# A shorter warm-up of TensorE on a smaller tile of zeros, and a longer stretch by product at the end of a two-layer matmul kernel

## What was changed

The zeros are written for one chunk of `x_lo` in place of two, and the warm-up matmuls take both their operands from it. `WARM` goes from 20 to 18, with `FILL` still 3, so there are 21 warm-up matmuls for 23. `TOGETHER` goes from 3 to 4: the last 4 chunks of the last block go product by product, and `last_products` runs over 4 chunks in each of its two column halves. The number of other products does not change.

```diff
-    WARM = 20
+    WARM = 18
     FILL = 3
...
-    TOGETHER = 3
+    TOGETHER = 4
...
-            dve.memset(x_part(1, KT - 2, KT).bitcast(F32), 0.0).then_inc(zeros_ready, 1)
+            dve.memset(x_part(1, KT - 1).bitcast(F32), 0.0).then_inc(zeros_ready, 1)
...
-                mm = pe.matmul(warm[:], x_part(1, KT - 2)[:, 0:P], x_part(1, KT - 1), start=(i == 0),
+                mm = pe.matmul(warm[:], x_part(1, KT - 1)[:, 0:P], x_part(1, KT - 1), start=(i == 0),
                                stop=(i == WARM + FILL - 1))
```

## The program it belongs to

```python
# 8 sequences, weight [8, 2048, 2048], W [2048, 2048], lora_As [32, 2048, 16], lora_Bs [32, 16, 2048]
x = x + einsum('bsi,boi->bso', x, weight[itok_B_3_7])
base_out = einsum('bti,oi->bto', x, W) + b
lora_h = einsum('bti,bir->btr', x, lora_As[itok_B_0_23])
lora_out = einsum('btr,bro->bto', lora_h, lora_Bs[itok_B_0_23])
x = x + base_out + lora_out * 2.0
```

## Baseline

| | |
|---|---|
| median of 3 runs | 354.66 us (354.4 to 354.99) |
| the profiled execution | 354.0 us, span 352.2 us |
| spans of cores 0 to 7 | 351.8, 351.4, 351.0, 349.8, 351.2, 352.2, 352.2, 351.3 us |
| TensorE busy on the slowest core | 345.8 us (98%) |
| VectorE, ScalarE busy | 223.9 us (64%), 137.8 us (39%) |
| one matmul of 512 columns | 389 ns from start to end, pipelined |

### Its profile

How to read it: one execution, slowest core, us unless ns; L and a number is a source line. 1 busy time by engine, 2 the same in 40 slices (tenths; PEclk the granted TensorE clock), 3 DMA queues, 4 the chain that set the end, 5 groups by cost and what they waited for, 6 DMA issues and landing times.

```text
span 352.2 us, 4001 instructions; the slowest of 8 cores (349.8 to 352.2 us)
## 1 busy us (share of the span) xinstructions
PE 345.8 (98%) x1520; PEld 286.2 (81%) x1520; DVE 223.9 (64%) x335; ACT 137.8 (39%) x194; POOL 38.5 (11%) x39
## 2 busy tenths in 40 slices
PE   7999999999999999999999999999999999999995
PEld 6888888888888888888888888888888888888884
DVE  2554242282357777541389999986689988777452
ACT  2533323172143343321252355844427334744420
POOL 3442221212211222111000000000000000000000
PEclk9999999999999999999999999999999999999999
DMA  4889683323221314313352773734332899971056
GB/s 146 214 254 248 221 195 119 95 86 119 67 112 63 119 60 121 118 60 87 123 179 91 156 231 97 174 123 148 132 136 89 177 214 185 234 149 29 2 128 111
DMA packets 13635, 47.66 MB, mean 135 GB/s; under 512 B 1680, under 2 KB 2064, under 8 KB 13488
## 3 DMA queue, kind: packets, MB, share of 16 engines
q1 hardware_dynamic: 8832, 29.71, 33.4%
q0 software_dynamic: 4784, 17.70, 16.4%
HBM read 43.21 MB, written 4.19 MB: 135 GB/s over the span
## 4 chain that ended last, share of the span: by engine, by line
PE 98%; DVE 0%; issue 0%
PE bank L754 49%; PE bank L869 14%; PE bank L870 14%; PE bank L874 14%; PE bank L803 2%; PE bank L767 2%; PE bank L776 1%; DVE x_lo L688 0%; PE bank L855 0%; PE bank L854 0%; PE bank L853 0%; DVE c L651 0%
## 5 line engine op out<-in xcount | busy, mean ns | idle before, releaser
L754 PE MATMUL bank<-x_hi,w_hi 128*128 128x512 f32 x256 | 98.6, 389 | 0.0
L754 PE MATMUL bank<-x_lo,w_hi 128*128 128x512 f32 x256 | 98.6, 389 | 0.0
L754 PE MATMUL bank<-x_hi,w_lo 128*128 128x512 f32 x256 | 98.6, 389 | 0.0
L874 PE MATMUL bank<-w_lo,x_hi 128*128 128x512 f32 x221 | 86.0, 389 | 0.0
L870 PE MATMUL bank<-w_hi,x_lo 128*128 128x512 f32 x221 | 86.0, 389 | 0.0
L869 PE MATMUL bank<-w_hi,x_hi 128*128 128x512 f32 x221 | 86.0, 389 | 0.0
L484 ACT ACTIVATE w_hi<-w_raw 128x512 fp32r<-128x512 f32 x96 | 56.8, 628 | 61.9 <-PE bank L874 30.5
L563 DVE TENSOR_TENSOR w_lo<-w_raw,w_hi 128x1024 fp32r<-128x1024 f32 x28 | 34.2, 1223 | 61.4 <-ACT w_hi L459 61.3
L629 DVE TENSOR_TENSOR w_lo<-w_raw,w_hi 128x512 fp32r<-128x512 f32 x96 | 62.5, 685 | 16.9 <-ACT w_hi L484 16.9
L459 ACT ACTIVATE w_hi<-w_raw 128x1024 fp32r<-128x1024 f32 x28 | 29.6, 1058 | 81.1 <-PE bank L754 80.8
L754 PEld LDWEIGHTS bank<-x_hi,w_hi 128*128 128x128 f32 x256 | 48.0, 188 | 10.1
(11 more groups left out here) (56 smaller groups left out, 190.1 us busy)
## 6 DMA issues: line engine op xcount, KB each, us to landing
w_raw<-w1T SPq DMA_DIRECT2D x16, 768.0 KB, 5.2
w_raw<-w1T SPq DMA_DIRECT2D x16, 512.0 KB, 5.3
y<-c SPq DMA_DIRECT2D x15, 256.0 KB, 9.4
x_raw<-xT SPq DMA_DIRECT2D x5, 512.0 KB, 5.9
x_raw<-xT SPq DMA_DIRECT2D x4, 256.0 KB, 4.5
x_last<-xT SPq DMA_DIRECT2D x1, 512.0 KB, 5.9
w_raw<-w0T,index POOLq DMA_INDIRECT x28, 4.4
b_raw<-bias SPq DMA_DIRECT2D x1, 256.0 KB, 6.6
```

The source lines that it names most:

```text
L754: mm = pe.matmul(bank[:], w0_split[g % SLOTS0][w_part][:, place], x_part(x_low, k), start=(k == 0 and not w_part and not x_low), stop=(k = ...
L874: mm = pe.matmul(bank[:], x_hi, w_lo[:], start=False, stop=ends, skip_group_check=goes_on)
```

## On the chip

Change in run time: -0.6%.

| | median us | lowest to highest | profiled execution | spans of cores 0 to 7 |
|---|---|---|---|---|
| before | 354.66 (5 runs) | 354.4 to 354.99 | 354.0 | 351.8, 351.4, 351.0, 349.8, 351.2, 352.2, 352.2, 351.3 |
| after | 352.53 (5 runs) | 352.22 to 353.03 | 352.34 | 350.4, 350.5, 350.4, 350.4, 349.5, 350.0, 350.4, 350.5 |

The ratio is 0.994, with a 95% interval of 0.9927 to 0.9954, so the gain is 1.6 to 2.6 us. The predicted 353.85 us and its range from 353.2 us up both lie above the measured time.

A forecast was written before the change was run, and what follows sets the result against it. The prediction took TensorE to bound the kernel after its wait for the zeros. It summed 0.7 us at the start + 0.15 at the end - 0.04 for one more halved chunk = 0.8 us, giving 353.85 us, between 353.2 and 354.6.

The forecast's parts named there:

- TensorE bounds the kernel, and what starts it earlier moves the end: Whole kernel: TensorE never idles after the zeros on the slowest core, so an earlier first real matmul should move the end.
- The start, forecast at 0.7 us: Kernel start: shorter zeros and two fewer matmuls save 0.9 us of warm-up; first weights limit the gain to 0.7 us.
- The end, forecast at 0.15 us: Last tile: its first half's store goes out 0.36 us earlier and hinders the last store less, counted as 0.15 us.
- The strongest way to no gain: Kernel start: cores with late weights, 0.4 us or nothing to win, set the end at about 354.3 us; within 0.2%: 0.42.
- The earlier wait for the last load: VectorE's order: last load waited for three operands earlier; the ring of 9 split operands, 1.36 us each, should cover it.

## Review

### Why the prediction was right in direction and wrong in size

The forecast was a gain of 0.8 us: 0.7 us at the start, 0.15 us at the end, 0.04 us lost to one more chunk cut in halves. The gain was 2.13 us (354.66 to 352.53 us). The main cause of the miss is the end: **doing the last 4 chunks product by product in place of 3, with nothing else changed, took the kernel from 354.03 to 352.93 us, 1.1 us, and the tail (from the start of a core's last addition to the end of its span) from 4.05 to 3.13 us in the mean of the eight cores.** It spreads the last stores over more time. The start brought about as much as forecast.

1. **TensorE bounds the kernel, and what starts it earlier moves the end: right.** From the first real matmul to the last addition the slowest core took 337.86 us before and 338.12 us after. The gain is at the two ends of the span; 0.26 us were given back between them.

2. **The start, forecast at 0.7 us: about right.** The zeros took 0.48 us in place of 0.91 and the warm-up started at 1.46 us in place of 1.99, 0.53 us where 0.45 was expected. The forecast said that the gather, and not the warm-up, would then set the start, and in one profile it does: on all eight cores the real work begins 0.75 us after the gather's landing, where it was up to 1.67 us. In a second profile of the changed kernel four cores still began 0.79 to 1.19 us after it. On the slowest core of each profile the real work began at 9.86 us before and at 8.88 us after, 0.98 us, but 0.38 us of that is that the gather landed earlier on that other core, which is luck; 0.60 us is the shorter wait (1.35 to 0.75 us), a little less than the 0.7 us forecast. With only the start changed, the slowest core began at 9.04 us, and two runs took 353.37 and 353.61 us against 354.03, some 0.5 us. The term is borne out, but no interval stands behind the 0.5.

3. **The end, forecast at 0.15 us: this is the step that failed.** The forecast looked at one distance only, that the first half of the last tile would be stored 0.36 us earlier ahead of the second, and guessed 0.15 us for what this takes off the last store's wait. With only the end changed, the gain was 1.1 us. A kernel that kept this distance at its old value, with the rest of the end changed, took 352.91 us, the same as with that distance longer too. What separates the kernels with long tails from those without is the time in which the last four stores (256, 256, 128 and 128 KB) are issued. Issued within 3.92 us they can run into each other: on the slowest core of before the DMA engines are busy almost without a break for 3.7 us and move 49 to 115 GB/s in half of it, and the span ends 4.48 us after the start of the last addition. Issued within 5.33 us, with only the end changed, that tail is 2.69 to 3.48 us on all cores; on core 4, for one, each store has drained, or nearly so, before the next.

4. **What shows that room for the stores shortens the tail, and what stays open.** Three matmuls that nobody reads, 0.68 us of added work put between the last two tiles of the old kernel, cost no measurable time: 354.31 us against 354.38, with tails of 3.24 us on average where the kernel before had 4.05. And with the last 4 chunks by product but the last three stores as close as they used to be, the tails stayed short (3.04 us on average, 353.47 us against 354.38). So it is no single distance; more room at either place is enough. But the old distances do not always bring the long tail: two of eight cores of the kernel before had 3.10 and 3.14 us, and with two warm-up matmuls less and the old end (the last 3 chunks by product) six of eight had 3.11 to 3.53 us. With the old end the tails were 4.28 us or more in all but one of the pairs of cores (0 and 1, 2 and 3, and so on) whose last additions started less than 1 us apart, and 3.10 to 3.42 us in the three pairs more than 1.1 us apart. That the stores of both cores meet is the likely reason; no run tested it, and why more room in one core's own order then helps is open.

5. **The strongest way to no gain, that cores with a late gather set the end at 354.3 us: it did not come.** Before, the core that began latest (10.12 us, with a late gather) ended at 351.0 us, since its tail was 3.10 us; and after, no core needed more than 3.50 us there. Luck had a part: its gather had landed at 9.38 us, and in the profile of after none landed later than 8.59 us.

6. **The earlier wait for the last load, forecast as covered by the ring of nine operands: right.** On the slowest core of after the products of the second layer waited 0.1 us in all. Where a core waited for a split operand, 0.23 to 0.67 us on some cores of the kernels before and after and of the variants, it was near 213 us and not at the end.

How the rows were misread: the trace of before showed the last two additions and the issues of their stores, from which the 0.36 us was reckoned. The time from that last addition to the end, 4.48 us, was not asked about. Two of the eight cores did it in 3.1 us in the same execution, so more than a microsecond lay open. The Trainium skill, "DMA: Bandwidth & Descriptors", section "Anatomy of one DMA — SWDGE (gpsimd) path", gives a DMA about 2.0 us fixed plus its bytes over 436 GB/s, most of the fixed part being the receipt of the write. For 128 KB that makes an estimate of 2.3 us. These stores are of the hardware queue, not of the page's kind, but the half stores agree where they are alone (2.1 us on core 4 with only the end changed) and not where they are crowded (3.9 us on the slowest core before, 4.3 us on a core with only the start changed).

What stays open is 0.5 us: the parts timed alone make 1.1 + 0.5 = 1.6 us, and the whole 2.13 us, and 2.1 us when it was timed again. The interval of the whole begins at 1.6 us, so the two may agree. Or the parts may help each other: with only the start changed the tails were 4.48 us on average, against 4.05 us before, and the pairs of cores were at most 0.93 us apart, against 1.24 us; with the end changed too, the tails were 3.32 us. The runs do not tell.

### What to carry to other kernels

At the end of a kernel, look at the time from the last computation to the end of the span on every core, and compare it with what one store alone takes; if it is longer, try to spread the last few stores over more time. Here a reordering that did so gained 1.1 us, while added useless work only paid for itself. A change of order that leaves the bounding engine's work as it is can still be worth more than one that shortens it. A warm-up should be over before the data it waits for comes on the slowest core, not on the average one.

### What the runs showed of the hardware

- **Stores that follow closely can be slow out of proportion.** The last three stores, 512 KB, kept the 16 engines of the slowest core of before busy for 3.7 us. At the same distances, but with 1.36 us more between them and the store ahead, a half store landed in 2.0 to 2.6 us on every core, and so it did at the old distances on the cores whose tails were short (2.4 to 2.8 us). Alone, a 256 KB store ran at up to 393 GB/s and was through in about 1 us, and a 128 KB half, in rows of 1 KB, at up to 340 GB/s in about 0.5 us.
- **Cores go in pairs.** In the kernels with crowded stores the tails of cores 0 and 1, 2 and 3, 4 and 5, 6 and 7 agree with each other much more than with the rest: before 4.38 and 4.36, 3.10 and 3.14, 4.28 and 4.34, 4.48 and 4.34 us; with two warm-up matmuls less cores 2 and 3 had 5.11 and 4.81 us and all others 3.1 to 3.5 us. The longest tails are those of the pairs whose last additions started closest together (0.00 and 0.11 us). That the one core's stores meet the other's would explain it, but was not shown. The Trainium skill, "HBM Reference", section "Specifications (TRN2)", says that the two cores of a pair share their memory's bandwidth, with some 358 GB/s for each. The pairs agree with that, the 49 to 115 GB/s do not follow from it, and no run here kept one core of a pair still.
- **The pace of the warm-up matmuls rises at a different time on each core.** These are stretches of 1 us of before, core 5: length, busy time of each engine with its instructions in brackets, then the granted clock, the DMA's share and GB/s.

```profile
core 5: us, PE busy (x) PEld busy (x) DVE busy (x) ACT busy (x) POOL busy (x), PEclk, DMA share, GB/s
...
5.50:6.50 1.00, 1.00 (x4) 0.73 (x3) 0.36 (x1) 0.60 (x1) 0.80 (x1) 1.00 0.27 107
6.50:7.50 1.00, 1.00 (x4) 0.81 (x3) 0.33 (x1) 0.00 (x0) 0.15 (x1) 1.00 0.74 242
```

Core 0, the same execution:

```profile
5.50:6.50 1.00, 1.00 (x5) 0.79 (x4) 0.25 (x1) 0.63 (x1) 0.82 (x1) 1.00 1.00 240
6.50:7.50 1.00, 1.00 (x6) 0.82 (x5) 0.44 (x1) 0.00 (x0) 0.12 (x1) 1.00 0.77 274
```

Both began their warm-up at 1.99 us, and both records show a granted clock of 1.00, the 2.4 GHz level, which does not explain it. Core 0 ran its 23 matmuls in 7.29 us and core 5 in 8.41 us; that is why the warm-up held back the slowest cores most. That is 0.37 us for each matmul on core 5, where real matmuls of the same size follow each other every 0.23 us. The Trainium skill, "TensorE: Matmul & The Clock Gate", section "Part 1: The HAM clock gate (the "warmup" mystery)", warns that clock events in traces have been seen to be unreliable; these rows agree, as the pace changes under a record that stays at 1.00.
